# Statistics three units ahead, and whole-unit transfers, in a group-normalized depthwise convolution

**Trace summary.** One profiled execution on the slowest core, in us unless ns is written; L12 is line 12 of the kernel. 1 busy time (PEld: TensorE's weight loads), 2 busy tenths in 40 slices (PEclk: granted clock), 3 DMA queues, 4 the chain that ended last, 5 costly groups with the idle time before them and its releaser, 6 DMA issues.

```text
span 1093.0 us, 32329 instructions
## 1 busy us (share of the span) xinstructions
PE 950.8 (87%) x13824; PEld 660.2 (60%) x13824; DVE 940.9 (86%) x1989; ACT 659.1 (60%) x1186; POOL 805.5 (74%) x388
## 2 busy tenths in 40 slices
PE   0889889889889889889889889889889889899897
PEld 0556656566656566556566566656566566666564
DVE  5798898898898898898898898898898898898873
ACT  3565665665765665765665765665755655755661
POOL 0377777777777777777777777777777777777787
PEclk9999999999999999999999999999999999999999
DMA  9599999999999999999999999999999999999744
GB/s 356 215 348 351 339 346 340 344 345 348 344 346 339 348 344 347 342 344 343 348 344 347 344 343 337 350 353 337 350 338 339 348 353 340 344 345 336 278 170 203
DMA packets 60624, 362.73 MB, mean 332 GB/s; under 512 B 7105, under 2 KB 11329, under 8 KB 60481
## 3 DMA queue, kind: packets, MB, share of 16 engines
q1 hardware_dynamic: 60480, 360.67, 90.4%
HBM read 184.49 MB, written 176.16 MB: 330 GB/s over the span
## 4 chain that ended last, share of the span: by engine, by line
DVE 51%; PE 34%; issue 14%; DMA 1%; DVEq 0%; SPq 0%; POOLq 0%; POOL 0%; ACT 0%
DVE moments L228 33%; PE conv L378 31%; DVE t L284 13%; PE averages L345 3%; DVE scratch L261 1%; DVE scratch L266 1%; DVE rstd L271 1%; DVE rstd_raw L257 1%; DMA x<-x_in 1%; DVEq L283 0%; DVE shift L276 0%; POOLq L57 0%; POOL x L462 0%; SPq L123 0%; DVE square_sum L252 0%
## 5 line engine op out<-in xcount | busy, mean ns | idle before, releaser
L462 POOL TENSOR_TENSOR x<-x,t 128x896 f32<-128x896 f32 x384 | 805.3, 2097 | 283.0 <-DVE t L284 282.9
L378 PE MATMUL conv<-g,weights 64*64 64x448 f32 (+1 forms) x12288 | 938.2, 450 | 18.8 <-DVE t L284 18.8
L378 PEld LDWEIGHTS conv<-g,weights 64*64 64x64 f32 x12288 | 631.2, 133 | 277.3 <-issue 114.1
L199 ACT ACTIVATE g<-x,shift,rstd 128x336 f32<-128x336 f32 x1024 | 580.8, 661 | 161.5 <-DVE shift L276 161.5
L284 DVE SCALAR_TENSOR_TENSOR t<-conv,bias_plus_one,g 128x896 f32<-128x896 f32 x384 | 439.5, 1145 | 118.9 <-PE conv L378 118.9
L228 DVE BATCH_NORM_STATS2 moments<-x 128x6 f32<-128x336 f32 x1024 | 447.7, 496 | 4.2 <-DMA x<-x_in 4.2
L192 ACT ACTIVATE std<-averages,eps 128x16 f32<-128x16 f32 x64 | 17.6, 275 | 235.5 <-PE averages L345 235.5
L345 PE MATMUL averages<-moments,matrices 64*64 64x16 f32 x1024 | 49.6, 209 | 113.9 <-DVE moments L228 113.7
L345 PEld LDWEIGHTS averages<-moments,matrices 64*64 64x64 f32 x1024 | 45.3, 136 | 144.6 <-DVE moments L228 121.0
L186 ACT ACTIVATE weights<-taps,tap_scale 128x504 f32<-128x504 f32 x96 | 61.4, 705 | 0.0
L345 PEld LDWEIGHTS averages<-square_sum,matrices 64*64 64x64 f32 x512 | 40.4, 133 | 2.9 <-DVE square_sum L252 2.0
(11 more groups left out here) (10 smaller groups left out, 5.9 us busy)
## 6 DMA issues: line engine op xcount, KB each, us to landing
x<-x_in SPq DMA_DIRECT2D x192, 896.0 KB, 7.9
out<-x SPq DMA_DIRECT2D x192, 896.0 KB, 4.9
taps<-taps_in SPq DMA_DIRECT2D x32, 252.0 KB, 8.0
matrices<-matrices_in SPq DMA_DIRECT2D x1, 64.0 KB, 4.1
masks<-masks_in SPq DMA_DIRECT2D x1, 1.5 KB, 3.9
alpha<-alpha_in SPq DMA_DIRECT2D x1, 0.5 KB, 4.2
bias<-bias_in SPq DMA_DIRECT2D x1, 0.5 KB, 5.1
```

The lines of the kernel that those rows point to most:

```text
L199: last = nc.scalar.activation(g[:, u % G_SLOTS, :, b, 1:1 + PATCHES], x[:, u % X_SLOTS, :, b, :], ACT.Identity, scale=rstd[:, u % 2, b:b + ...
L378: return nc.tensor.matmul(conv[pair % PSUM_PAIRS][into * HALF:(into + 1) * HALF, j, :, first:last], weights[inputs, u // UNITS_PER_GROUP % ...
L462: nc.gpsimd.tensor_tensor(xp, xp, tp, ALU.add).then_inc(pair_added, 1)
```

**Old kernel.**

| | before |
|---|---|
| time, median of 3 runs | 1093.99 us (1093.96 to 1094.96) |
| profiled execution, its own time | 1094.77 us |
| its span in the profile | 1093.0 us |
| PE (TensorE matmul) busy | 950.8 us (87%) |
| DVE (VectorE) busy | 940.9 us (86%) |
| POOL (GpSimd) busy | 805.5 us (74%) |
| ACT (ScalarE) busy | 659.1 us (60%) |
| DMA | 362.73 MB, mean 332 GB/s, queue busy 90.4% of 16 engines' span |
| chain that ended last | DVE 51%, PE 34%, issue 14%, DMA 1% |

**Reference program.**

```python
def _gn(v, G=32, eps=1e-5):
    B_, H_, W_, C_ = v.shape
    g = v.reshape(B_, H_, W_, G, C_ // G)
    m = jnp.mean(g, axis=(1, 2, 4), keepdims=True)
    s = jnp.var(g, axis=(1, 2, 4), keepdims=True)
    return ((g - m) / jnp.sqrt(s + eps)).reshape(v.shape)

def _L0_conv_ref(x, kernel, alpha, bias):
    conv = lax.conv_general_dilated(x, rhs, window_strides=(1, 1), padding='SAME',
                                    feature_group_count=ch)   # depthwise, 5 x 5
    gate = conv * alpha[0, 0] + bias[0, 0]
    return gate * x + x

x = x + _L0_conv_ref(_gn(x), kernel, alpha, bias)
```

**Modification.** VectorE now works on the moments of unit u+3 all through unit u (3, 3, 2, 3, 3 and 2 images after the six pairs' gates) in place of the rest of unit u+2 and the start of unit u+3. TensorE averages the means of unit u+2 around the fourth pair and its squares around the sixth pair of unit u. The steps that need the mean stand behind the third gate, and those that need the root ahead of the sixth. Loads and stores take a whole unit at a time, with one semaphore per slot; a load waits for the store of that slot that was issued just before it. Stores take the 112 lanes of the unit's own rows and not all 128. The last unit's store stays in three parts.

```diff
-            def load(u, c):
+            def load(u):
                 slot, visit = u % X_SLOTS, u // X_SLOTS
                 if visit:
-                    sp.wait_ge(x_stored[slot][c], visit * 16)
-                jobs = slice(c * CHUNK_JOBS, (c + 1) * CHUNK_JOBS)
-                sp.dma_start(x[:, slot, jobs].rearrange("p n b j -> p (n b j)"),
-                             x_in[u, :, c, :]).then_inc(x_loaded[slot][c], 16)
-            def store(u, c):
-                sp.wait_ge(pair_added, u * PAIRS + (c + 1) * CHUNK_PAIRS)
...
+                    sp.wait_ge(x_stored[slot], visit * 16)
+                sp.dma_start(x[:, slot].rearrange("p n b j -> p (n b j)"),
+                             x_in[u]).then_inc(x_loaded[slot], 16)
+
+            def store(u):
+                sp.wait_ge(pair_added, (u + 1) * PAIRS)
+                sp.dma_start(out[u], x[FIRST:FIRST + MAIN_TOTAL, u % X_SLOTS].rearrange("p n b j -> p (n b j)")
+                             ).then_inc(x_stored[u % X_SLOTS], 16)
...
-            for u in range(UNITS):
-                ahead = u + X_SLOTS - 1
-                more = u >= 1 and ahead < UNITS
-                if u >= 1:
-                    store(u - 1, 1)
-                if more:
-                    load(ahead, 0)
-                if u >= 1:
-                    store(u - 1, 2)
-                if more:
-                    load(ahead, 1)
-                if u % 2 == 1 and u // 2 + 2 < GROUPS:
-                    load_taps(u // 2 + 2)
-                store(u, 0)
-                if more:
-                    load(ahead, 2)
-            store(UNITS - 1, 1)
-            store(UNITS - 1, 2)
+            for u in range(UNITS - 1):
+                store(u)
+                if u + X_SLOTS < UNITS:
+                    load(u + X_SLOTS)
+                if u % 2 == 0 and u // 2 + 2 < GROUPS:
+                    load_taps(u // 2 + 2)
+            for c in range(LAST_STORES):
+                store_part(UNITS - 1, c)
...
-            statistics(2, range(0, 9))
+            statistics(2, range(UNIT_IMAGES))
 
             for u in range(UNITS):
                 near, far = u + 2, u + 3
                 gate(u, 0)
-                if near < UNITS:
-                    statistics(near, range(9, 12))
+                if far < UNITS:
+                    statistics(far, range(0, 3))
                 gate(u, 1)
-                if near < UNITS:
-                    statistics(near, range(12, 16))
+                if far < UNITS:
+                    statistics(far, range(3, 6))
                 gate(u, 2)
-                if far < UNITS:
-                    statistics(far, range(0, 2))
-                gate(u, 3)
                 if near < UNITS:
                     subtract_mean(near)
                     square_offsets(near)
                     sum_squares(near)
+                if far < UNITS:
+                    statistics(far, range(6, 8))
+                gate(u, 3)
+                if far < UNITS:
+                    statistics(far, range(8, 11))
                 gate(u, 4)
                 if far < UNITS:
-                    statistics(far, range(2, 5))
-                gate(u, 5)
-                if far < UNITS:
-                    statistics(far, range(5, 9))
+                    statistics(far, range(11, 14))
                 if near < UNITS:
                     invert_root(near)
                     newton_product(near)
                     newton_correction(near)
                     correct_rstd(near)
                     find_shift(near)
+                gate(u, 5)
+                if far < UNITS:
+                    statistics(far, range(14, 16))
...
                 for p in range(PAIRS):
-                    if 2 <= u + 1 < UNITS and p == 0:
-                        average_squares(u + 1, 0)
-                    if u + 2 < UNITS and p == 4:
+                    if u + 2 < UNITS and p == 3:
                         average_means(u + 2, 0)
+                    if u + 2 < UNITS and p == 5:
+                        average_squares(u + 2, 0)
                     convolve(u * PAIRS + p)
-                    if 2 <= u + 1 < UNITS and p == 0:
-                        average_squares(u + 1, 1)
-                    if u + 2 < UNITS and p == 4:
+                    if u + 2 < UNITS and p == 3:
                         average_means(u + 2, 1)
+                    if u + 2 < UNITS and p == 5:
+                        average_squares(u + 2, 1)
```

More of the change, by code:

```diff
@@ L31 @@
 PAIRS = JOBS // 2
-CHUNKS = 3
-CHUNK_JOBS = JOBS // CHUNKS
-CHUNK_PAIRS = CHUNK_JOBS // 2
+LAST_STORES = 3
 RUN = 512 // UNIT_IMAGES
@@ L91, in build @@
         newton_a, newton_b = scratch[:, 1, 0:UNIT_IMAGES], scratch[:, 2, 0:UNIT_IMAGES]
-        x_loaded = [[sem(f"x_loaded{s}_{c}") for c in range(CHUNKS)] for s in range(X_SLOTS)]
-        x_stored = [[sem(f"x_stored{s}_{c}") for c in range(CHUNKS)] for s in range(X_SLOTS)]
+        x_loaded = [sem(f"x_loaded{s}") for s in range(X_SLOTS)]
+        x_stored = [sem(f"x_stored{s}") for s in range(X_SLOTS)]
+        ends_stored = [sem(f"ends_stored{c}") for c in range(LAST_STORES)]
         taps_loaded = [sem(f"taps_loaded{s}") for s in range(W_SLOTS)]
@@ L117, in _, with store_part @@
         def _(sp):
-            def load(u, c):
+            def load(u):
                 slot, visit = u % X_SLOTS, u // X_SLOTS
                 if visit:
-                    sp.wait_ge(x_stored[slot][c], visit * 16)
-                jobs = slice(c * CHUNK_JOBS, (c + 1) * CHUNK_JOBS)
-                sp.dma_start(x[:, slot, jobs].rearrange("p n b j -> p (n b j)"),
-                             x_in[u, :, c, :]).then_inc(x_loaded[slot][c], 16)
-            def store(u, c):
-                slot = u % X_SLOTS
-                sp.wait_ge(pair_added, u * PAIRS + (c + 1) * CHUNK_PAIRS)
[L129 to L132, removed]
+                    sp.wait_ge(x_stored[slot], visit * 16)
[5 more added lines that the diff above has]
+                             ).then_inc(x_stored[u % X_SLOTS], 16)
+            def store_part(u, c):
+                sp.wait_ge(pair_added, u * PAIRS + (c + 1) * PAIRS // LAST_STORES)
+                size = JOBS // LAST_STORES
+                sp.dma_start(out[u, :, c * size * JOB:(c + 1) * size * JOB],
+                             x[FIRST:FIRST + MAIN_TOTAL, u % X_SLOTS, c * size:(c + 1) * size].rearrange("p n b j -> p (n b j)")
+                             ).then_inc(ends_stored[c], 16)
             def load_taps(group):
@@ L138, in load_taps @@
                              taps_in[group]).then_inc(taps_loaded[group % W_SLOTS], 16)
-            load(0, 0)
+            load(0)
             sp.dma_start(matrices[:], matrices_in).then_inc(constants_loaded, 16)
@@ L144, in _ @@
             sp.dma_start(bias[:], bias_in.to_broadcast([P, 1])).then_inc(constants_loaded, 16)
-            load(0, 1)
-            load(0, 2)
             load_taps(0)
             for u in range(1, X_SLOTS):
-                for c in range(CHUNKS):
-                    load(u, c)
+                load(u)
                 if u == 1:
                     load_taps(1)
-            for u in range(UNITS):
-                ahead = u + X_SLOTS - 1
-                more = u >= 1 and ahead < UNITS
-                if u >= 1:
-                    store(u - 1, 1)
-                if more:
-                    load(ahead, 0)
-                if u >= 1:
-                    store(u - 1, 2)
-                if more:
-                    load(ahead, 1)
-                if u % 2 == 1 and u // 2 + 2 < GROUPS:
-                    load_taps(u // 2 + 2)
-                store(u, 0)
-                if more:
-                    load(ahead, 2)
-            store(UNITS - 1, 1)
-            store(UNITS - 1, 2)
+            for u in range(UNITS - 1):
[3 more added lines that the diff above has]
+                if u % 2 == 0 and u // 2 + 2 < GROUPS:
+                    load_taps(u // 2 + 2)
+            for c in range(LAST_STORES):
+                store_part(UNITS - 1, c)
             for slot in range(X_SLOTS):
-                visits = (UNITS - slot + X_SLOTS - 1) // X_SLOTS
-                for c in range(CHUNKS):
-                    sp.wait_ge(x_stored[slot][c], visits * 16)
+                visits = (UNITS - 1 - slot + X_SLOTS - 1) // X_SLOTS
+                sp.wait_ge(x_stored[slot], visits * 16)
+            for c in range(LAST_STORES):
+                sp.wait_ge(ends_stored[c], 16)
         @block.scalar
@@ L225, in statistics @@
                     if b == 0:
-                        for c in range(CHUNKS):
-                            dve.wait_ge(x_loaded[slot][c], (u // X_SLOTS + 1) * 16)
+                        dve.wait_ge(x_loaded[slot], (u // X_SLOTS + 1) * 16)
                     last = nc.vector.bn_stats(moments[:, u % 2, b].rearrange("p e n -> p (e n)"),
@@ L500, in _lay_out_x @@
                 result[:, :, half * HALF + k, job] = a.transpose(3, 0, 1, 2)
```

(6 more changed lines are left out.)

**Outcome.** New time over old: 1.065, so slower.

The kernel became slower: 1167.12 us median (1161.54 to 1179.97, 4 runs) against 1094.14 us; the ratio is 1.065, with a 95% interval of 1.061 to 1.069. The ratio leaves out the run of 1179.97 us, which was in the slow state. The forecast was 1040 us and a range up to 1078 us.

What follows compares the result with a forecast made beforehand. It took a two-unit loop of compute and store plus load as the bound, (15.2 + 15.5) / 2, with mixing 15.6 us a unit; 49 + 59 x 15.6 + 2 x 15.2 + 3 x 13.8 gave 1041, predicted 1040 us, range 1018 to 1078.

Steps and rivals of the forecast that it cites:

- The exchange between moments and averages: Inside a unit, TensorE's wait for moments (113.7 us) and VectorE's following wait for the convolution (118.9 us) should vanish.
- The prediction's 1.8 us a unit for the moments: TensorE's wait for the moments before the averages, 113.7 us in all, put at about 1.8 us a unit.
- the compute period of 15.2 us: Steady time per unit on VectorE and TensorE: their work unchanged, small leftovers added, 15.2 us against 16.44 us before.
- a loop of two units: From a unit's last addition through store and load to the statistics two units on: (15.2 + 15.5) / 2, about 15.4 us.
- the 15.5 us for store plus load: A slot's whole store, then the load waiting for it: about 15.5 us together, with about 1 us fixed.
- the prediction's own sum: Whole kernel: 49 us head and tail + 59 x 15.6 + 2 x 15.2 + 3 x 13.8 is 1041 us.
- Its terms for the store (6.0 + 1 us) and the load (6.6 + 1 us): Data times of a 2.41 MB store and a 2.75 MB load, about 400 and 421 GB/s, plus about 1 us fixed.
- The fixed time of about 1 us: Part of a transfer independent of bytes, read from the old last store: 0.92 MB landed 3.0 us after issue.
- Fewer lanes would mean less time: Whole-unit stores: 2.41 MB against a load's 2.75 MB, at about 400 GB/s, so 6.0 us for the store's data.
- Transfers as large as possible, at about 1 us of fixed time each: Whole-unit transfers, a store of 2.41 MB and a load of 2.75 MB, priced by bytes over rate plus about 1 us.
- The way to slower that the prediction named: Transfers at 368 GB/s with 3 us fixed each: store plus load 20 us, kernel about 1147 us; slower overall 0.11.

**Why the prediction was wrong.**

**The main cause of the measured outcome** is that a unit's load waits for the whole store of its slot, with nothing else in the queue at the handover, and that both start only after the unit's last addition. With the old chunked transfers and the new order of the compute the kernel took 1004 us (1000 us when the chunk stores take 112 lanes); with the new transfers it takes 1167 us. Over 100 to 1050 us the DMA share was 0.81, as much as 3.4 of 17.7 us without a transfer in each unit. With the same late start, lanes and bytes, but store and load cut into three chunks so that the load follows chunk by chunk, it took 1098 us: 69 of the 167 us between the kernels with 112-lane stores. With whole loads, but stores issued in parts as the pairs are added, it took 1138 us, 29 us less. The chunks with both issued through the unit gave all 167 us, more than the two steps alone (98 us) add up to.

**The exchange between moments and averages would vanish: right.** TensorE's wait for the moments fell from 113.7 to 27.3 us, VectorE's wait for the convolution from 118.9 to 35.0 us. (The prediction's 1.8 us a unit for the moments has the two waits at the start in it, 27.1 us; the other 62 units waited 1.4 us each.) Alone, the new order gave 1004 us against the 1041 us forecast for the whole change; the compute period of 15.2 us was put too long, it is 14.62 us when nothing disturbs it and 14.79 us in the median.

**The transfers are a loop of two units: right in form, wrong in its main term.** The prediction took half of (compute + store and load), 15.2 + 15.5 us. The step that failed is the 15.5 us for store plus load. Measured are 10.1 us on average from a store's issue to its load's issue, and 9.9 us until the load has landed: 20.0 us. From the landed load to the issue of the store that closes the loop it takes 15.5 us on average (15.0 us in the turn from 503.95 to 518.99 us). The same formula gives (15.5 + 20.0) / 2, about 17.7 us, and the loads of the trace follow each other at 17.70 us (59 loads from 67.10 to 1093.85 us). With 17.7 in place of 15.6 us the prediction's own sum gives 1165 us, where the span is 1165.6 us, so nothing but the period was missing. Its terms for the store (6.0 + 1 us) and the load (6.6 + 1 us) add up to 14.6 and not 15.5 us; the missing 5.4 us lie in these places:

- The store's data were put at 6.0 us and take 7.8 us in an empty queue.
- The store is issued while the load of the unit before still moves: issued at 501.43, that load landed at 503.93 us, 2.5 us in which the store has the engines only in part (2.3 us on average). The prediction gave every transfer an empty queue. Of the store's 10.1 us about 1 us lies above the 9.0 us that the first one took alone.
- The load was put at 7.6 us and takes 9.9 us. Its data run at 375 GB/s and not at 421, and in its last microseconds the next store is in the queue.

The fixed time of about 1 us was read from a wait of 3.0 us that begins after the issue. The last store of before landed 3.6 us after its issue began; its first data packet came 0.83 us after the issue, and its completion 0.35 us after the last one, so 1.2 us are fixed there.

**Fewer lanes would mean less time: wrong.** The prediction scaled the store with its bytes, at the rate of stores of 128 lanes. In an empty queue the data of a whole-unit store of 112 lanes took 7.8 us (308 GB/s), those of 128 lanes 7.2 us (381 GB/s): the smaller one takes longer. The changed kernel with all 128 lanes stored was 23 us faster (1144.5 us), while with chunks in a full queue 112 lanes were 0.4% faster. The Trainium skill, "SBUF — State Buffer", section "Door 1: The DMA port swizzle", states that the bandwidth of a DMA depends on how many of the 16 SBUF ports its partitions reach. By the table of that section lanes 8 to 119 still reach all 16, so this rule alone gives no lower rate; the traces show that 128 lanes have the higher one, and why stays open.

**Transfers as large as possible, at about 1 us of fixed time each: too cheap.** The Trainium skill, "DMA: Bandwidth & Descriptors", section "Rules for kernel authors", advises at least 1 MiB per DMA and to join small transfers. Here the measurement decides otherwise: chunks of 0.8 and 0.9 MB with several in flight moved 353 GB/s, one transfer of 2.4 to 2.8 MB after the other 291 GB/s over a unit. While the whole load's data ran it moved 375 GB/s, so the loss lies at the handover more than in the size, and no run here has whole transfers with several in flight.

**The way to slower that the prediction named was nearly what happened.** It gave store plus load 20 us, a unit 17.4 us and the kernel 1147 us; measured are 20.0, 17.7 and 1167. Its own formula gives 17.6 us and 1159 us. Its reason was another one, though: it put 3 us of fixed time on each transfer, where 1.2 us are fixed in an empty queue and the rest is the slower 112-lane store, the shared queue and the last rows of a store, which end one after another. The windows used for pricing showed transfers several in the queue, and none a transfer that waits for another.

**What to carry to other kernels.**

When a load reuses the slot of a store that was only just issued, price the pair from issue to landing, with what stands ahead in the queue and with a nearly empty stretch between them (2.2 us lost on average here, over 3 us in long turns), and not bytes over rate. Keep more than one transfer in flight per slot: chunks whose loads wait only for their own chunk's store were worth 69 us here, issuing them through the unit another 98 us. A queue that issues in program order also holds back an early store behind its wait for another one (2.6 us here). Test an order of compute and a form of transfer apart: here one was worth -90 us and the other +163 us.

**What the hardware showed beside this.**

The granted TensorE clock was 0.96 over the changed kernel's span and 0.998 before. In one stretch TensorE stood idle for 4.4 us for want of a gate, the granted clock fell to 0.50 (the 1.2 GHz level) at about 594 us, and the next 32 convolution matmuls took 4.75 us, where they take 2.52 us at 1.00:

```profile
595.09 4.75 PE L369 MATMUL conv<-g,weights 64*64 64x448 f32 x32 [4.37 <-DVE t L273]
```

```profile
506.38 2.52 PE L369 MATMUL conv<-g,weights 64*64 64x448 f32 x32 [1.96 <-DVE t L273]
```

So a late load can cost more than its own wait. How much of the 163 us came in this way was not isolated. TensorE was busy 991.2 us, against 943.5 us with the new order and the old transfers, so that 48 us is about the most it can be; the clock was 0.979 when store and load went in three chunks, so a part of those 69 us may have come back through it. With the old order of the compute and the new transfers the clock stayed at 0.995 and a unit still took 17.2 us, so most of the long period does not need it.
